# Expert down projection: one matmul per block on half of the array's rows instead of two matmuls on all of them

### What is the reference?

```python
g = jnp.einsum('nd,edf->enf', flat, Wg)      # 64 experts, D=256, F=64
u = jnp.einsum('nd,edf->enf', flat, Wu)
h = jax.nn.silu(g) * u
hw = h * combine.T[:, :, None]               # four experts per token
out = jnp.einsum('enf,efd->nd', hw, Wd)
# ... two shared experts are added to out; then
x = x + attention(layernorm(x)) * silu(out)
```

### Which lines change?

The down weights leave the packed expert weights and become an array of their own, loaded by a second DMA for each block, onto partitions 0 to 63 for the first block of a pair and 64 to 127 for the second. The gated rows of the two blocks lie on the same two halves. A block's down projection is then one matmul of 64 contracted rows and 256 columns, where it was two of 128 rows (half of them zeros) and 128 columns. The results of the two blocks go to different banks of ps_y.

```diff
@@ -533,23 +533,20 @@
         hs_lo = sbuf(experts, "hs_lo", [P, SH, P], F32R)
         NBUF = 2
         WBUF = 4
-        DOWN = KC * 2 * F
-        DW = WE - DOWN
-        HALVES = D // DW
-        assert HALVES * F == P
+        assert 2 * F == P
         x_in = sbuf(experts, "x_in", [P, WBUF, 2, D])
         we = sbuf(experts, "we", [P, WBUF, 2, WE])
+
+        wd = sbuf(experts, "wd", [P, WBUF, D])
         xe = sbuf(experts, "xe", [P, NBUF, KC, 2 * P])
         gate_e = sbuf(experts, "gate_e", [P, NBUF, 2 * P])
-
-
-        he = sbuf(experts, "he", [P, NBUF, HALVES, 2 * P])
+        he = sbuf(experts, "he", [P, NBUF, P])
         y_out = sbuf(experts, "y_out", [P, WBUF, 2, D])
 
         experts_ps = ExitStack()
         ps_x = [psum(experts_ps, f"ps_x{i}", [P, KC, 2 * P]) for i in range(NBUF)]
         ps_gu = [psum(experts_ps, f"ps_gu{i}", [P, 512]) for i in range(NBUF)]
-        ps_y = [psum(experts_ps, f"ps_y{i}", [P, 2, D]) for i in range(NBUF)]
+        ps_y = psum(experts_ps, "ps_y", [P, 2, NBUF, D])
 
         ps_sg = psum(experts_ps, "ps_sg", [P, SHC])
         ps_su = psum(experts_ps, "ps_su", [P, SHC])
@@ -614,6 +610,7 @@
                     _, experts_of = nc.values_load_multi_w_load_instructions(pair, engines=(mybir.EngineType.SP,), min_val=0, max_val=E - 1)
                     for k, e in enumerate(experts_of):
                         sp.dma_start(we[:, i, k, :], w_expert[bass.ds(e, 1)].rearrange("e p n -> p (e n)")).then_inc(we_loaded[i], 16)
+                        sp.dma_start(wd[k * F:(k + 1) * F, i, :], w_down[bass.ds(e, 1)].rearrange("e p n -> p (e n)")).then_inc(we_loaded[i], 16)
                 duos(sp, step, 0)
 
             @block.tensor
@@ -676,7 +673,7 @@
 
                         w = (i - 1) % WBUF
                         pe.wait_ge(xe_ready, d)
-                        pe.wait_ge(we_loaded[w], 32 * (j + 1 if i else j))
+                        pe.wait_ge(we_loaded[w], 64 * (j + 1 if i else j))
                         if on(d, 3):
                             pe.wait_ge(hid_ready, d - 2)
                         for k in range(2):
@@ -689,15 +686,12 @@
                     if on(d, 2):
 
                         w = (i + 2) % WBUF
-                        if isinstance(d, int) and d == 2:
-                            pe.wait_ge(he_cleared, 1)
                         pe.wait_ge(hid_ready, d - 1)
-                        if on(d, 4):
-                            pe.wait_ge(y_copied, d - 3)
+                        if on(d, 3):
+                            pe.wait_ge(y_copied, d - 2)
                         for k in range(2):
-                            cols = slice(k * P, (k + 1) * P)
-                            for h in range(HALVES):
-                                last = nc.tensor.matmul(ps_y[n][:, k, h * DW:(h + 1) * DW], he[:, n, h, cols], we[:, w, k, DOWN:WE], start=True, stop=True)
+                            rows = slice(k * F, (k + 1) * F)
+                            last = nc.tensor.matmul(ps_y[:, k, n, :], he[rows, n, :], wd[rows, w, :], start=True, stop=True)
                         last.then_inc(y_done, 1)
                     if on(d, 0):
                         shared_part(i, j, isinstance(j, int) and j == 0)
@@ -760,15 +754,12 @@
                     for k in range(2):
                         nc.gpsimd.indirect_dma_start(x_in[:, i, k, :], None, xn_rows,
                                                      bass.IndirectOffsetOnAxis(token_of[:, 2 * d + k:2 * d + k + 1], 0)).then_inc(xe_loaded[i], 16)
-                    if d == 0:
-                        nc.gpsimd.memset(he[:, :, :, :], 0.0).then_inc(he_cleared, 1)
 
             @block.vector
             def _(dve):
                 for k, w in enumerate(SH_PARTS):
                     dve.wait_ge(sh_hi_ready, k + 1)
                     nc.vector.tensor_tensor(sh_lo[:, w], sh_raw[:, w], sh_hi[:, w].bitcast(F32), ALU.subtract).then_inc(sh_lo_ready, 1)
-                dve.wait_ge(he_cleared, 1)
                 steps_done = [0]
 
                 def then(ins):
@@ -816,14 +807,15 @@
                         dve.wait_ge(gate_ready, d)
                         if on(d, 3):
                             dve.wait_ge(y_done, d - 2)
-                        for h in range(HALVES):
-                            last = nc.vector.tensor_tensor(he[h * F:(h + 1) * F, 1 - n, h, :], ps_gu[1 - n][F:P, 0:2 * P], gate_e[F:P, 1 - n, :], ALU.mult)
+                        for k in range(2):
+                            cols = slice(k * P, (k + 1) * P)
+                            last = nc.vector.tensor_tensor(he[k * F:(k + 1) * F, 1 - n, :], ps_gu[1 - n][F:P, cols], gate_e[F:P, 1 - n, cols], ALU.mult)
                         last.then_inc(hid_ready, 1)
                     if on(d, 2):
                         dve.wait_ge(y_done, d - 1)
                         if on(d, 6):
                             dve.wait_ge(y_stored[(i + 2) % WBUF], 16 * (j if i >= 2 else j - 1))
-                        nc.vector.tensor_copy(y_out[:, (i + 2) % WBUF, :, :], ps_y[n][:, :, :]).then_inc(y_copied, 1)
+                        nc.vector.tensor_copy(y_out[:, (i + 2) % WBUF, :, :], ps_y[:, :, n, :]).then_inc(y_copied, 1)
                     if i == 3 and on(d, 0):
                         dve.wait_ge(wa_hi_ready, j + 1)
                         cols = slice(j * WSTEP, (j + 1) * WSTEP) if isinstance(j, int) else bass.ds(j * WSTEP, WSTEP)
@@ -1466,8 +1458,7 @@
         "g_norm": L0_attn_g_norm.reshape(D // 128, 128).T, "g_out": L0_attn_g_out,
         "wr_t": L0_ffn_Wr.T, "r_bias": L0_ffn_router_bias, "aff_rows": aff_rows,
         "w1_t": L0_ffn_te_W1.T, "b1": L0_ffn_te_b1[:, None], "w2_t": L0_ffn_te_W2.T, "b2": L0_ffn_te_b2,
-        "w_expert": np.concatenate([by_chunk(np.concatenate([L0_ffn_Wg, L0_ffn_Wu], axis=2), 2 * F),
-                                    L0_ffn_Wd.reshape(E, F, 128 // F, D * F // 128).transpose(0, 2, 1, 3).reshape(E, 128, -1)], axis=2),
+        "w_expert": by_chunk(np.concatenate([L0_ffn_Wg, L0_ffn_Wu], axis=2), 2 * F), "w_down": L0_ffn_Wd,
         "w_shared": shared,
         "ident_in": np.eye(128, dtype=np.float32), "tri_in": np.triu(np.ones((128, 128), np.float32), 1),
         "iota_in": np.arange(128, dtype=np.float32),
```

More of the change, by code:

```diff
@@ L25, with build @@
 TOPK = 4
-def build(nc, x, w_attn, g_norm, g_out, wr_t, r_bias, aff_rows, w1_t, b1, w2_t, b2, w_expert, w_shared, ident_in, tri_in, iota_in, out):
+def build(nc, x, w_attn, g_norm, g_out, wr_t, r_bias, aff_rows, w1_t, b1, w2_t, b2, w_expert, w_down, w_shared, ident_in, tri_in, iota_in, out):
     B, N, D = x.shape
@@ L575, in build @@
         we_loaded = [sem(f"we_loaded{i}") for i in range(WBUF)]
-        he_cleared = sem("he_cleared")
         xe_turned = sem("xe_turned")
```

### What does the profiler show before the change?

How to read it: one execution, slowest core, us unless ns; L and a number is a source line. 1 busy time by engine, 2 the same in 40 slices (tenths; PEclk the granted TensorE clock), 3 DMA queues, 4 the chain that set the end, 5 groups by cost and what they waited for, 6 DMA issues and landing times. The chain is left out here.

```text
span 823.7 us, 18051 instructions
## 1 busy us (share of the span) xinstructions
PE 708.3 (86%) x5606; PEld 628.1 (76%) x5607; DVE 650.8 (79%) x1299; ACT 452.3 (55%) x1183; POOL 471.8 (57%) x418
## 2 busy tenths in 40 slices
PE   1701369999999999579999999999999999999993
PEld 1600159999999999468888888888888888888873
DVE  5199958666666666378889899889898898998995
ACT  1502133444444444277777677677776776776760
POOL 1100074555555551177777777776777776777760
PEclk9855579999999999899999999999999999999998
DMA  6200077999999998112112121221221221222211
GB/s 230 83 0 0 3 216 226 294 288 295 288 297 292 289 292 255 45 46 60 56 54 72 57 81 53 70 70 55 61 70 58 64 70 64 62 68 56 77 52 64
DMA packets 60355, 99.52 MB, mean 121 GB/s; under 512 B 10240, under 2 KB 35584, under 8 KB 60192
## 3 DMA queue, kind: packets, MB, share of 16 engines
q1 hardware_dynamic: 39856, 56.51, 22.3%
q0 software_dynamic: 9216, 25.18, 11.1%
q10 hardware_dynamic: 11248, 17.41, 5.6%
HBM read 77.96 MB, written 21.10 MB: 120 GB/s over the span
## 5 line engine op out<-in xcount | busy, mean ns | idle before, releaser
L761 POOL DMA_INDIRECT x_in<-xn_rows,token_of x128 | 123.3, 963 | 166.6 <-POOLq L240 76.1
L1383 POOL TENSOR_TENSOR pair_lo<-pair_f,pair_hi 128x512 fp32r<-128x512 f32 x64 | 89.9, 1404 | 68.2 <-ACT pair_hi L1235 68.2
L1326 DVE TENSOR_TENSOR w_lo<-w_f,w_hi 128x1024 fp32r<-128x1024 f32 x64 | 114.7, 1792 | 3.7 <-ACT w_hi L1213 3.6
L1205 ACT ACTIVATE w_f<-ps_s 128x1024 f32<-128x1024 f32 x64 | 65.7, 1027 | 88.9 <-PE ps_s L1065 88.8
L820 DVE TENSOR_TENSOR he<-ps_gu,gate_e 64x256 f32<-64x256 f32 x128 | 54.7, 427 | 67.1 <-ACT gate_e L739 66.1
L1395 POOL TENSOR_TENSOR q_scale<-q_var,minus_half 128x4 f32<-128x4 f32 x64 | 75.6, 1181 | 28.1 <-DVE q_var L1345 26.6
L1380 POOL TENSOR_TENSOR pair_f<-w_f 128x512 f32<-128x512 f32 x64 | 83.4, 1304 | 4.1 <-ACT w_f L1205 2.3
L1063 PE MATMUL ps_q<-wa_hi,xs_hi 128*128 128x256 f32 x256 | 76.9, 301 | 0.0
L1369 POOL DMA_INDIRECT sh_raw<-slot_y,slots x64 | 68.8, 1074 | 12.4 <-issue 12.4
L1333 DVE TENSOR_TENSOR ot_lo<-ot_f,ot_hi 128x512 fp32r<-128x512 f32 x64 | 74.6, 1166 | 1.4 <-ACT ot_hi L1229 1.4
L1168 PE MATMUL ps_acc<-wa_hi,ot_hi 128*128 128x256 f32 x256 | 71.4, 279 | 2.9 <-DVE ot_lo L1333 2.9
(11 more groups left out here) (221 smaller groups left out, 2189.2 us busy)
## 6 DMA issues: line engine op xcount, KB each, us to landing
we<-w_expert SPq DMA_DIRECT2D x128, 192.0 KB, 3.5
slot_y<-y_out ACTq DMA_DIRECT2D x64, 256.0 KB
rec_b<-rec_line SPq DMA_DIRECT2D x64, 256.0 KB, 3.2
wa_raw<-w_attn SPq DMA_DIRECT2D x16, 272.0 KB
x_sb<-x SPq DMA_DIRECT2D x8, 256.0 KB, 5.7
xn_rows<-x_sb SPq DMA_DIRECT2D x2, 1024.0 KB, 4.5
x_in<-xn_rows,token_of POOLq DMA_INDIRECT x128
x_back<-x SPq DMA_DIRECT2D x8, 256.0 KB, 3.7
```

The lines of the kernel that those rows point to most:

```text
L761: nc.gpsimd.indirect_dma_start(x_in[:, i, k, :], None, xn_rows, bass.IndirectOffsetOnAxis(token_of[:, 2 * d + k:2 * d + k + 1], 0)).then_i ...
L1326: nc.vector.tensor_tensor(w_lo[:, i, :, :], w_f[:, :, :], w_hi[:, i, :, :].bitcast(F32), ALU.subtract).then_inc(w_lo_ready, 1)
L1383: nc.gpsimd.tensor_tensor(pair_lo[:, :], pair_f[:, :], pair_hi[:, :].bitcast(F32), ALU.subtract).then_inc(pair_lo_ready, 1)
```

### What were the times without the change?

| | |
|---|---|
| median of three runs | 830.7 us (828.92 to 832.93) |
| profiled execution, its own time | 825.52 us |
| its span | 823.7 us, 18051 instructions |
| PE busy | 708.3 us (86%) |
| PEld busy | 628.1 us (76%) |
| DVE busy | 650.8 us (79%) |
| ACT busy | 452.3 us (55%) |
| POOL busy | 471.8 us (57%) |
| DMA | 99.52 MB, mean 121 GB/s |
| L700, down matmuls | 67.7 us busy in 512 records |
| L820, gated rows | 54.7 us busy in 128 instructions |
| loads of expert weights | 128 of 192 KB, 3.5 us to landing |

### What was predicted before the run?

The prediction took SyncE to bound the expert stage: 3.1 us plus 2 x 0.52 makes 4.1 us a pair, taken as 3.95 against 3.4. Over some 60 pairs that adds 60 x 0.55 = 33 us: 864 us, range 828 to 884.

### Did it help?

Slower: a run takes 3.8% more time than it did.

| | before | after |
|---|---|---|
| median | 831.64 us (4 runs, 828.92 to 832.93) | 863.88 us (4 runs, 857.83 to 866.49) |
| span of the profiled execution | 823.7 us | 862.5 us |
| time of one pair, from SyncE's reads | 3.40 us | 3.99 us |
| first turn (L673, L670) to last down matmul | 106.9 to 332.8 us: 225.9 | 111.5 to 371.2 us: 259.7 |

The change makes the kernel slower, by a ratio of 1.0382 (95% interval 1.032 to 1.0443), 32 us. Of the 38.8 us between the two spans, 33.8 lie in the expert stage, and most of the rest (4.6) before its first turn, which in the other kernels here starts anywhere from 105 to 113 us.

The account below looks back on a forecast made before the run.

Parts of the forecast that it names:

- SyncE was nearly full: Expert stage: SyncE waited only 8.5 us between 200.1 and 298.6 us, slack 0.3 us in a 3.4 us pair.
- the 3.1 us of SyncE's own work a pair: SyncE in the expert stage before the change: about 90 / 29 = 3.1 us of work in a 3.4 us pair.
- The price of the two issues: SyncE, expert stage: two more DMA issues a pair at 0.52 us each raise its 3.1 us to 4.1.
- SyncE's reads would shrink only slightly: SyncE's expert-number reads: with less contention and fewer unlisted waits, a pair takes 3.95 us instead of 4.1.
- "part of": SyncE's expert-number reads: part of their 477 to 1373 ns may be contention, which would shrink; no separate size given.
- TensorE's gain would fall off the path: TensorE's down matmuls: overlapping row tiles save 0 to 0.45 us a pair, which no longer shortens the kernel.
- the case that SyncE keeps up: Expert stage: if SyncE keeps up, TensorE's overlap gives 0.25 us a pair, 64 x 0.25 = 16 us.
- The way to the other side: SyncE, expert stage: short 64-partition issues or 0.5 us reads let it keep up, 815 us; faster by over 0.5%: chance 0.15.
- The second thought: Expert stage, if SyncE keeps up: the DMA engines, at share 0.97, may bind instead, and nothing changes; within 0.5%: chance 0.08.

### Why was the prediction right?

The prediction said 864 us, from SyncE; measured were 863.88. The main cause is the one it named: the change adds two DMA issues a pair, these run on SyncE's instruction sequencer, and that waited only 0.3 us in a pair of 3.40 us. After the change it works without a pause, a pair takes 3.99 us, and TensorE waits for its weights. That the number agrees to 0.2 us is luck: two terms of the sum were off by about 0.4 and 0.5 us a pair, in opposite directions. The proof is the old kernel with each weight load merely issued as two halves of its partitions: no other change, and it went from 829.94 to 869.79 us. Taking three of four reads off the same sequencer in the changed kernel brought it down from 863.88 to 843.68 us, and taking the down weights' issues away brought it to 822.16 us, below the old kernel.

**That SyncE was nearly full: right.** The busy table shows nothing of it, as issues aren't counted as busy. It was read from 8.5 us of waits in 100 us, and the 3.1 us of SyncE's own work a pair that followed agrees with the single records.

**The price of the two issues, 2 x 0.52 = 1.04 us a pair: too small.** The step took the new issues at the price of the old. An issue onto 64 partitions takes 0.47 to 0.48 us where one onto 128 takes 0.33, and an old issue that follows such a one took 0.45. From the first issue's start to the last one's end the mean went from 0.86 to 2.32 us, 1.46 more. The comparison that shows that the partitions do it: four issues a pair onto 128 partitions each gave 842.82 us, four onto 64 partitions each 869.79 us, for the same bytes.

**That SyncE's reads would shrink only slightly: too cautious.** The sum allowed for 0.15 us less out of reads and waits. The mean read fell from 1.17 to 0.48 us, 0.69 less. Everything else on the sequencer grew by 0.12 us, which the sum didn't have; 0.03 of it is the load of attention weights in every fourth pair, whose issue went from 0.33 to 0.45 us. So SyncE's own work went 3.10 + 1.46 - 0.69 + 0.12 = 3.99 us, 0.59 above the old pair, where the prediction had 0.55. The prediction put the long reads down to contention, if with a "part of". What makes them long stays open: with 128 KB a pair less to move, at a DMA share of 0.85 instead of 0.97, the old kernel's reads still took 1.24 us (median).

**That TensorE's gain would fall off the path: right.** It is there, but for the case that SyncE keeps up its size was put too high, at 0.25 us a pair. With the down weights loaded once in both kernels, so that SyncE keeps up in both, the two row tiles gave 829.81 - 822.16 = 7.65 us, 0.12 a pair. From the first down matmul to the next matmul it took 0.63 us instead of 0.81 (0.90 by the weight loads, as the prediction read it), and the later start of the first small tile gave back 0.10. The Trainium skill, in TensorEngine Tiling (Array Packing), section Theoretical Speedup, puts a contracted dimension of 64 or less at up to 2x; here the down group is 0.81 / 0.63 = 1.3 times as fast, and less with its later start counted.

**The way to the other side: half of it happened.** The prediction named a case in which the kernel gets faster: short issues for 64 partitions, or reads of 0.5 us, let SyncE keep up. The reads did come down to 0.48 us, the issues became longer and not shorter, and SyncE didn't keep up. The second thought, that the DMA engines might bind at their share of 0.97, was wrong for this kernel: with 128 KB a pair less to move, the old kernel took 829.81 us against 829.94.

The Trainium skill, in Trainium Kernel Development and Optimization, section Key Constraints, says that issuing DMAs from several engines "only saves the sequencer's issue time". No run here issued the weights from several engines. The trace shows that in this kernel the issue time is just what bounds: the DMA engines' share was 0.83, below the 0.97 of before, while TensorE waited for its loads.

### What carries over to other kernels?

Count what each sequencer does in a step, as carefully as the engines: number of issues times the time from one to the next, register reads, and address work. A sequencer that hardly waits in a stage may be the next bound though no busy share shows it, and a new small DMA per tile can cost more there than a matmul saves: here 32 us against 7.65. If a load must be split, try it along the columns first, on 128 partitions: in this kernel that cost 11 us, by partitions 40. Price array tiles with the later start of the first small one. Whether the changed kernel wins once its new loads are issued from another engine's sequencer wasn't run.

### What did the runs show of the hardware?

- The time of a DMA issue on SyncE's sequencer went by partitions, not by bytes: 0.33 us onto 128 partitions (128 KB, 64 KB and 192 KB alike), 0.47 us onto 64 partitions (96 KB and 64 KB alike). It isn't only the issue's own partitions: one onto 128 right behind one onto 64 took 0.45 us. Why is open.
- The read of two numbers from SBUF by SyncE took 0.48 us (median, 200 to 300 us) in the three kernels whose sequencer never waited there and that read once a pair, 1.27 us in the kernel before and 1.24 us in it with less to move. What makes it longer is open; the DMA share isn't enough to explain it.
- Two matmuls on the two 64-row tiles of the array overlap: their records start in twos, 6 ns apart, and four of 256 columns took 0.63 us from the first start to the next matmul, against 0.81 us for eight of 128 columns on the whole array. The first of them starts 0.10 us later after the gate and up matmuls than one on the whole array does.
- A DMA share of 0.97 wasn't a bound: moving an eighth less (254 GB/s against 291, 200 to 300 us) changed nothing within about 0.3%.
